# Attention weights split on chip, a denser first stage, and both routings with fewer passes

**Profile.** The page is one execution under the profiler, slowest core; times in us unless marked ns, Lnnn a source line. Parts: engine busy times, 40 slices in busy tenths (PEclk is TensorE's granted clock), DMA queues, the critical chain, the costliest instruction groups (busy, mean ns, idle before and its releaser), DMA issues.

```text
span 1325.5 us, 26369 instructions
## 1 busy us (share of the span) xinstructions
PE 1217.5 (92%) x10296; PEld 789.0 (60%) x10296; DVE 619.9 (47%) x1154; ACT 509.0 (38%) x1302; POOL 503.5 (38%) x407
## 2 busy tenths in 40 slices
PE   7998999999986889999999999999998999999970
PEld 5533777677664665655565565564435776777650
DVE  5994122222214767777677776633881222222120
ACT  2412111111111378888788878751212111111100
POOL 0043455555542373333233223000213555555543
PEclk8998999999998999999999999999998999999995
DMA  8899999999998944344534533331948999999977
GB/s 330 328 392 336 330 323 318 326 315 310 313 299 208 311 117 108 89 112 101 139 81 112 145 95 81 81 136 57 363 154 287 327 323 321 325 321 319 321 184 133
DMA packets 199450, 307.31 MB, mean 232 GB/s; under 512 B 21664, under 2 KB 120352, under 8 KB 199328
## 3 DMA queue, kind: packets, MB, share of 16 engines
q1 hardware_dynamic: 165712, 237.53, 55.6%
q0 software_dynamic: 23808, 57.69, 19.0%
q10 hardware_dynamic: 9808, 10.42, 2.4%
HBM read 222.47 MB, written 61.87 MB: 215 GB/s over the span
## 4 chain that ended last, share of the span: by engine, by line
PE 78%; DVE 8%; issue 4%; ACT 4%; DMA 3%; POOL 2%; SPq 0%; ACTq 0%; DVEq 0%; POOLq 0%
PE ps L376 23%; PE ps L392 13%; PE ps L441 5%; PE ps L484 4%; PE ps L472 4%; PE ps L452 4%; PE ps L359 4%; PE ps L498 4%; PE ps L427 2%; PE ps L286 2%; PE ps L324 2%; PE ps L323 2%; PE ps L535 2%; ACT ps L751 1%; PE ps L539 1%
## 5 line engine op out<-in xcount | busy, mean ns | idle before, releaser
L376 PE MATMUL ps<-bufT,gu 128*64 128x96 f32 x6144 | 307.7, 257 | 14.4 <-issue 13.4
L376 PEld LDWEIGHTS ps<-bufT,gu 128*64 128x64 f32 x6144 | 290.9, 174 | 29.8 <-issue 22.0
L1128 DVE TENSOR_REDUCE Mx<-ps 128x1 f32<-128x512 f32 x256 | 170.7, 684 | 76.1 <-PE ps L452 75.7
L751 ACT ACTIVATE ps<-ps,Mx 128x512 f32<-128x512 f32 x256 | 174.7, 684 | 38.8 <-DVE Mx L1128 38.2
L392 PE MATMUL ps<-wd,h 64*96 64x512 f32 x768 | 180.4, 602 | 3.2 <-DVE osb L1045 3.2
L1035 DVE TENSOR_TENSOR h<-sg,ps 128x288 f32<-128x288 f32 x64 | 29.1, 455 | 322.0 <-PE ps L376 290.8
L764 ACT ACTIVATE PT<-ps 128x512 f32<-128x512 f32 x256 | 158.2, 618 | 49.6 <-PE ps L472 47.1
L706 ACT COPY bufT<-ps 128x384 f32<-128x384 f32 x128 | 60.3, 476 | 290.7 <-PE ps L359 191.7
L1257 POOL DMA_INDIRECT buf<-xn_d,tok x128 | 129.9, 1015 | 99.5 <-issue 57.2
L1045 DVE TENSOR_SCALAR osb<-ps,gt 96x512 f32<-96x512 f32 x128 | 89.9, 742 | 135.0 <-PE ps L392 107.2
L452 PE MATMUL ps<-St 96*128 96x512 f32 x256 | 119.2, 483 | 8.8 <-ACT ps L751 6.2
(11 more groups left out here) (157 smaller groups left out, 1632.4 us busy)
## 6 DMA issues: line engine op xcount, KB each, us to landing
gu<-in_L_ffn_w_gate SPq DMA_DIRECT2D x128, 384.0 KB
gu<-in_L_ffn_w_up SPq DMA_DIRECT2D x128, 384.0 KB
wd<-in_L_ffn_w_down SPq DMA_DIRECT2D x192, 256.0 KB
St<-HL SPq DMA_DIRECT2D x186, 128.0 KB, 2.3
wqk<-wp_d SPq DMA_DIRECT2D x32, 512.0 KB, 5.3
xn_d<-XN SPq DMA_DIRECT2D x24, 256.0 KB, 3.8
X<-in_L_attn_X SPq DMA_DIRECT2D x4, 1024.0 KB, 10.8
ya_d<-X SPq DMA_DIRECT2D x4, 1024.0 KB, 19.0
```

Of the source, the lines that this page charges most:

```text
L376: t = e.matmul(bk[64 * k:64 * k + 64, CAP * j:CAP * j + CAP], gu[:, 2 * k + m, c, j:F:3], f.bufT[(2 * q + k) % 4][:, c, :], start=(c == 0) ...
L751: e.activation(bk, bk, ACT.Exp, bias=Mx[:, qt, hl:hl + 1], accum_out=Dn[:, qt, hl:hl + 1]).then_inc(a_den, 1)
L1128: e.tensor_reduce(Mx[:, qt, hl:hl + 1], bank((4, 5, 7)[n % 3]), AX, ALU.max, negate=True).then_inc(a_max, 1)
```

**Starting point.**

| what | us |
|---|---|
| median of 3 runs | 1324.22 |
| the profiled execution's own time | 1327.72 |
| its span | 1325.5 |
| TensorE (PE) busy | 1217.5 |
| VectorE (DVE) busy | 619.9 |
| ScalarE (ACT) busy | 509.0 |
| GpSimd (POOL) busy | 503.5 |

**Computes.**

```python
def _grouped_topk(logits, bias):                 # E=64 experts, G=8 groups, KG=4, K=6
    scores = jax.nn.sigmoid(logits)
    scores_b = scores + bias[None, :]
    gs = scores_b.reshape(-1, G, E // G)
    group_scores = jnp.sum(jax.lax.top_k(gs, 2)[0], axis=-1)
    gidx = jax.lax.top_k(group_scores, KG)[1]
    ...                                          # other groups' experts to -inf
    topk_ids = jax.lax.top_k(tmp, K)[1]
    topk_w = jnp.take_along_axis(scores, topk_ids, axis=-1)
    return topk_w / jnp.sum(topk_w, axis=-1, keepdims=True) * SCALE, topk_ids

def ffn(x):                                      # 2048 tokens of 512
    topk_w, topk_ids = _grouped_topk(x @ gate_w, bias)
    y = _routed_moe(x, topk_w, topk_ids, w_gate, w_up, w_down)   # at most 96 tokens each, F=192
    return y + jax.nn.silu(x @ ws_gate) * (x @ ws_up) @ ws_down

x = x + 0.5 * ffn(layernorm(x))
x = x + attention(layernorm(x))                  # its own layernorm, 16 heads, qkv = Xn @ W_in
x = x + 0.5 * ffn(layernorm(x))
```

**Change tried.** The weights of attention are no longer split at the start and kept in DRAM: the first unit's part and the value part are loaded raw during the last expert steps and split between experts and attention, and each later unit's part is loaded raw, copied on VectorE (j = 11) and subtracted on GpSimd (j = 12) of an earlier unit. The first stage takes its moments and square roots ahead of the tiles, loads the router's and shared weights between the input's groups, drops four filling matmuls and moves two of three shared products to an earlier place. In both routings the ranks of the eight groups come from 15 comparisons that have the tie rule in them, and the six best come from one `match_replace` with two padding columns of a large value. The shared expert's down products of two tiles share one pass: their 64-row remainders run side by side in two halves of the array.

```diff
-        wp_d = nc.dram_tensor("wp_d", [128, 2, 4, 3 * D], F32, kind="Internal").ap()
...
+        qk0 = at("qk0", 35 * KB, [128, 4, 2, 128])
+        v0 = at("v0", 39 * KB, [128, 4, D])
+        qkr = at("qkr", AW + 4 * KB, [128, 4, 2, 128])
...
-        def pe_shared_down(e, f, gq, js=range(4)):
-            for j in js:
-                i = 4 * gq + j
-                if i >= 2:
+        def pe_shared_down(e, f, gq, pairs=(0, 1)):
+            h = f.hTs[gq % 2]
+            for r in pairs:
+                i = 4 * gq + 2 * r
+                a, b = slice(256 * r, 256 * r + 128), slice(256 * r + 128, 256 * r + 256)
+                if i:
                     e.wait_ge(f_shc, 16 * f.n + i - 1)
                 else:
                     e.wait_ge(f_xT, 16 * f.n + NT)
                 e.wait_ge(f_hs, 4 * f.n + gq + 1)
-                h = f.hTs[gq % 2]
-                e.matmul(bank(i % 2), h[:, 0, 128 * j:128 * j + 128], f.wsd[:, 0, :], start=True, stop=False)
-                e.matmul(bank(i % 2), h[0:64, 1, 128 * j:128 * j + 128], f.wsd[0:64, 1, :], start=False, stop=True).then_inc(f_dn, 1)
+                e.matmul(bank(0), h[:, 0, a], f.wsd[:, 0, :], start=True, stop=False, skip_group_check=True)
+                if i:
+                    e.wait_ge(f_shc, 16 * f.n + i)
+                e.matmul(bank(0), h[0:64, 1, a], f.wsd[0:64, 1, :], start=False, stop=True, tile_position=(0, 0),
+                         skip_group_check=True).then_inc(f_dn, 1)
+                e.matmul(bank(1), h[64:128, 1, b], f.wsd[64:128, 1, :], start=True, stop=False, tile_position=(64, 0),
+                         skip_group_check=True)
+                e.matmul(bank(1), h[:, 0, b], f.wsd[:, 0, :], start=False, stop=True, skip_group_check=True).then_inc(f_dn, 1)
...
-            pe_shared_up(e, f, 0, (2,) if f.n else (1, 2))
+            pe_shared_up(e, f, 0, (2,))
             pe_shared_up(e, f, 1)
-            pe_shared_up(e, f, 2)
+            pe_shared_up(e, f, 2, (0, 1))
             pe_keys(e, f)
+            pe_shared_up(e, f, 2, (2,))
             pe_shared_down(e, f, 0)
...
-                if g < 2:
-                    pe_warm(e, 2)
-                if g == 2:
-                    pe_shared_up(e, f1, 0, (0,))
+                if g == 0:
+                    pe_shared_up(e, f1, 0, (0, 1))
...
+        def act_first_weights(e):
+
+            e.wait_ge(f_d, E)
+            e.wait_ge(s_wqk, 32)
+            e.copy(wqk[:, 0, :, :, :], qk0[:, :, :, :]).then_inc(w_hi, 1)
+            e.wait_ge(s_wv, 16)
+            e.copy(wv[0][:, :, :], v0[:, :, :]).then_inc(w_hi, 1)
...
-            for g in range(4):
-                act_root(e, f1, g)
-                for i in range(4 * g, 4 * g + 4):
-                    act_tile(e, f1, i)
-                    if i in (5, 8, 10):
-                        act_cast(e, (5, 8, 10).index(i))
+            act_root(e, f1, 0)
+            for i in range(4):
+                act_tile(e, f1, i)
+            act_root(e, f1, 1)
+            act_root(e, f1, 2)
+            for i in range(4, 8):
+                act_tile(e, f1, i)
+            act_root(e, f1, 3)
+            for i in range(8, 12):
+                act_tile(e, f1, i)
+            e.preload_act_table(ACT.Sigmoid)
+            for i in range(12, 16):
+                act_tile(e, f1, i)
             act_route(e, f1)
             act_experts(e, f1)
+            act_first_weights(e)
             for r in range(2):
...
+        def dve_first_weights(e):
+
+            e.wait_ge(w_hi, 1)
+            e.tensor_tensor(wqk[:, 1, :, :, :], qk0[:, :, :, :], wqk[:, 0, :, :, :].bitcast(F32), ALU.subtract).then_inc(w_lo, 1)
+            e.wait_ge(w_hi, 2)
+            e.tensor_tensor(wv[1][:, :, :], v0[:, :, :], wv[0][:, :, :].bitcast(F32), ALU.subtract).then_inc(w_lo, 1)
+
+        def dve_weights(e, u):
+
+            e.wait_ge(s_wqk, 32 * u + 32)
+            e.tensor_copy(wqk[:, 0, :, :, :], qkr[:, :, :, :]).then_inc(w_hi, 1)
...
-            ga = G3.unsqueeze(2).to_broadcast([128, NT, NG, NG])
-            gb = G3.unsqueeze(3).to_broadcast([128, NT, NG, NG])
-
-            def r4(ap):
-                return ap.rearrange("p i (g j) -> p i g j", j=NG)
-
-            e.wait_ge(f_step, 21 * f.n + 7)
-            e.tensor_tensor(r4(P1), ga, gb, ALU.is_gt)
-            e.tensor_tensor(r4(P2), ga, gb, ALU.is_equal).then_inc(f_step, 1)
-            e.wait_ge(f_step, 21 * f.n + 8)
-            e.tensor_tensor(P2, P2, cE(C_LM), ALU.mult).then_inc(f_step, 1)
-            e.wait_ge(f_step, 21 * f.n + 9)
-            e.tensor_tensor(P1, P1, P2, ALU.add).then_inc(f_step, 1)
-            e.wait_ge(f_step, 21 * f.n + 10)
+
+            def above(g, j, k):
+                return P1[:, :, NG * g + j:NG * g + k], G3[:, :, j:k], G3[:, :, g:g + 1].to_broadcast([128, NT, k - j])
+
+            e.wait_ge(f_step, 15 * f.n + 7)
+            for g in range(NG):
+                if g:
+                    e.tensor_tensor(*above(g, 0, g), ALU.is_ge)
+                t = e.tensor_tensor(*above(g, g, NG), ALU.is_gt)
+            t.then_inc(f_step, 1)
+            e.wait_ge(f_step, 15 * f.n + 8)
             e.tensor_reduce(rank, grp(P1), AX, ALU.add).then_inc(f_step, 1)
             dve_shared_mul(e, f, 0)
-            e.wait_ge(f_step, 21 * f.n + 11)
+            e.wait_ge(f_step, 15 * f.n + 9)
             e.tensor_scalar(msk, rank, float(KG), None, ALU.is_lt).then_inc(f_step, 1)
-            e.wait_ge(f_step, 21 * f.n + 12)
+            e.wait_ge(f_step, 15 * f.n + 10)
             e.tensor_scalar(neg, msk, BIG, -BIG, ALU.mult, ALU.add).then_inc(f_step, 1)
-            e.wait_ge(f_step, 21 * f.n + 13)
-            e.tensor_tensor(grp(P1), s8, neg.unsqueeze(2).to_broadcast([128, 128, 8]), ALU.add).then_inc(f_step, 1)
-
-            e.wait_ge(f_step, 21 * f.n + R_MASK)
+            e.wait_ge(f_step, 15 * f.n + 11)
+            e.tensor_tensor(PM[:, :, 0:E].rearrange("p i (g j) -> p i g j", j=8), s8.rearrange("p (i g) j -> p i g j", g=NG),
+                            neg.rearrange("p (i g) -> p i g", g=NG).unsqueeze(3).to_broadcast([128, NT, NG, 8]), ALU.add)
+            e.memset(PM[:, :, E:E + 2], BIG).then_inc(f_step, 1)
+
+            e.wait_ge(f_step, 15 * f.n + R_MASK)
             for i in range(NT):
-                t = e.max(f.V8[:, i, :], P1[:, i, :])
+                t = e.max(f.V8[:, i, :], PM[:, i, :])
             t.then_inc(f_step, 1)
-            e.wait_ge(f_step, 21 * f.n + R_V8)
-            e.tensor_tensor(P3, P1, bE(f.V8[:, :, K - 1]), ALU.is_gt).then_inc(f_step, 1)
+            e.wait_ge(f_step, 15 * f.n + R_V8)
             for i in range(NT):
-                t = e.max_index(f.I8[:, i, :], f.V8[:, i, :], P1[:, i, :])
+                t = e.match_replace(PM[:, i, :], f.V8[:, i, :], PM[:, i, :], MARK)
             t.then_inc(f_step, 1)
+            e.wait_ge(f_step, 15 * f.n + R_REP)
+            e.scalar_tensor_tensor(out=P1, in0=PM[:, :, 0:E], scalar=MARK, in1=bE(cst[:, C_TK:C_TK + 16]),
+                                   op0=ALU.is_equal, op1=ALU.add).then_inc(f_step, 1)
             dve_shared_mul(e, f, 1)
-            e.wait_ge(f_step, 21 * f.n + 17)
-            e.tensor_copy(f.i6[:, :], f.I8[:, :, K - 1]).then_inc(f_step, 1)
-            e.tensor_tensor(SEL, P1, bE(f.V8[:, :, K - 1]), ALU.is_equal)
-            e.wait_ge(f_step, 21 * f.n + 18)
-            e.tensor_tensor(P2, cE(C_IE), bE(f.i6[:, :]), ALU.is_le).then_inc(f_step, 1)
-            e.wait_ge(f_step, 21 * f.n + 19)
-            e.tensor_tensor(P2, P2, SEL, ALU.mult).then_inc(f_step, 1)
-            e.wait_ge(f_step, 21 * f.n + R_EQ)
-            e.wait_ge(f_pst, 5 * f.n + R_REST)
-            e.scalar_tensor_tensor(out=P1, in0=P2, scalar=float(T), in1=W, op0=ALU.mult, op1=ALU.add).then_inc(f_step, 1)
...
+                    if j == 11 and u + 3 < NU:
+                        dve_weights(e, u + 3)
...
         def dve(e):
+            for i in range(4):
+                dve_moments(e, f1, i)
+            dve_root(e, f1, 0)
             for g in range(4):
                 for i in range(4 * g, 4 * g + 4):
-                    dve_moments(e, f1, i)
-                dve_root(e, f1, g)
-                for i in range(4 * g, 4 * g + 4):
                     dve_tile(e, f1, i)
-            for c in range(3):
-                dve_rest(e, c)
+                for k in {0: (1, 2), 1: (3,)}.get(g, ()):
+                    for i in range(4 * k, 4 * k + 4):
+                        dve_moments(e, f1, i)
+                    dve_spread(e, f1, k)
+                if g < 3:
+                    dve_root(e, f1, g + 1, False)
             dve_route(e, f1)
             dve_experts(e, f1)
+            dve_first_weights(e)
...
         def pool_route(e, f):
-            SC, SB, P1, P2, SEL, W, P3 = [r[:, :, :] for r in f.R]
-            tk = cst[:, C_TK:C_TK + 16].unsqueeze(2).to_broadcast([128, NT, E])
-            e.wait_ge(f_step, 21 * f.n + R_GT)
```

(143 more changed lines are left out.)

15 lines of the change are left out of this document (5 added, 10 removed).

**Effect.** Run time went up by 0.57%.

The changed kernel has a median of 1333.11 us over 11 runs (1329.5 to 1337.03), against 1325.14 for the kernel before over 11 runs. The ratio is 1.0057, with a 95% interval of 1.0041 to 1.0073: it is slower by about 8 us, where 26 us less had been forecast. So the two profiled times are only 1.0 us apart (1.4 in their spans) where the medians are 8.0 apart; in which stage the other 7 us lie is not shown.

The account below looks back on a forecast made before the run. TensorE was taken to be busy nearly throughout the expert stages and attention, with VectorE setting the start ahead of them; 8 + 9.5 + 9.4 + 1 - 2 = 26 us less gave 1298 us, range 1287 to 1309.

Parts of the forecast that it names:

- Routing begins near 41: 8 us: First stage: last normalised tile ends near 36 us, TensorE follows in 3, so routing begins near 41 instead of 48.99: 8 us.
- Fewer passes and shorter waits in the two routings, 9.5 and 9.4 us: Routings: 7.4 us less VectorE work each; first adds 2.1 of exposed subtraction (9.5), second about 2 of waiting (9.4).
- Three down products for four take 2 us off the second routing's wait: Second routing: a quarter fewer down products cut about 2 us of VectorE's 3.1 us wait for TensorE before the token list.
- Less traffic keeps the expert ring fuller, 1 us: First expert stage: some 9 MB less moved before the first experts should keep their ring fuller, perhaps 1 us gained.
- The splitting fits into idle time in attention, 2 us lost: Attention, 15 units: VectorE copy of 1.2 us and GpSimd subtraction of about 2.6 fit between two projections; 2 us lost overall.
- The rival in the prediction: Attention: 1.9 us of splitting exposed in each of 15 units brings back 28 us, giving 1327 us; chance of slower 0.03.

**Why the prediction was wrong.**

The main cause of the measured outcome is one wait in the first stage. The first routing stood still for 21.8 us until the last four normalised tiles were stored, because the changed issue order put their stores behind weights for the expert ring and copies of the input. With the stores put ahead of both, and nothing else changed, the kernel took 1318.2 us where the changed kernel beside it took 1333.5: 15.3 us, and the sign of the result turned, to 0.6% faster than the kernel before. The second cause is nearly as large: with the per-unit splitting of attention's weights left out as well, the kernel took 1304.4, another 13.8 us less.

- **"Routing begins near 41: 8 us."** This is the step that failed. The work of VectorE was counted rightly: the last tile was forecast near 36 us and ended at 36.9. But what starts the routing was taken to be the logits alone. The routing's first instruction also waits for the stores of tiles 12 to 15, whose buffers it overwrites, and the transfers issued ahead of those stores were not added up. The stores were issued from 45.9 us on and the last landed near 58.4, and the routing began at 58.65, 9.7 us later than before. With the stores ahead it began at 43.9, which is still 3 us later than forecast: behind the last tile the turning, the logits and the sigmoid took 7.6 us, and 5 had been allowed.
- **Fewer passes and shorter waits in the two routings, 9.5 and 9.4 us.** The totals were nearly right, in part by luck. The first routing's stretch to the token lists fell by 8.5 us, from 67.1 to 58.7, and the second's by 9.8, from 68.7 to 58.9. In the second, VectorE's busy time fell by 6.7 us (60.75 to 54.07) where 7.4 had been forecast, and its waits by 3.1 where 2 had been. The fifteen comparisons took 2.2 us against an estimate of 2.6, and the replacing search cost about 0.3 us more than the index search had.
- **Three down products for four take 2 us off the second routing's wait.** That wait fell by 1.3 us, from 3.1 to 1.8. The other 1.8 us of waiting that went had not been forecast; most of it is an earlier wait of 1.6 us for the shared expert's products.
- **Less traffic keeps the expert ring fuller, 1 us.** Not shown either way. The first expert stage took 283.5 us before, and 281.2 and 283.1 in two executions of the changed kernel.
- **The splitting fits into idle time in attention, 2 us lost.** This step failed too, by 11 us. Attention went from 502.9 to 515.7 us. With the splitting left out of all units but the first it took 502.1, and with VectorE's copy kept and GpSimd's subtraction left out, 503.7: the subtraction holds nearly all of it. It was priced well, 2.37 us against 2.6, but the slot it goes to was not looked at. Ahead of one of the first units GpSimd works through eight residual additions and a memset, 12.1 us in one piece, and the subtraction came behind them; TensorE waited 5.9 us for it, and then ran its first matmuls at a granted clock of 0.50 (2.04 us for four instead of 1.09). In the kernel before, GpSimd was idle for only 0.85 us between this work and the next unit's. Moving the additions behind the subtraction won only 3.1 us, since they then held up the next unit's rotation.
- **The rival in the prediction**, that the copies on VectorE delay the row maxima in each of 15 units and bring 28 us back. Its total, 1327 us, was near, and its mechanism was not there: the copies cost 1.6 us over all units. They took a median of 0.68 us and not the 1.2 that had been assumed.

The two misses make 28.5 us, 17.7 in the first stage and 10.8 in attention. The spans of the profiled executions are 1.4 us apart where 26 less had been forecast, a gap of 27.4, so the two misses account for it there; the medians have some 7 us more, and no stage was found for these. With both causes removed the kernel took 22.7 us less than the kernel before beside it, where the steps of the forecast other than the splitting add up to 28. Of the 5 us between, 3.8 are that the first routing then began at 44.8 us and not at 41.

**What to carry to other kernels.**

Where a stage begins with a wait that guards a reused buffer, add up what stands in the queue ahead of the transfer it waits for; shortening the work before that wait may only lengthen the wait, and a prefetch without a near deadline belongs behind it. The idle share of an engine over a stage (GpSimd was idle for 70% of attention before the change) does not tell whether there is room in the place where new work goes: look at that engine's timeline in the very slot, above all in the first rounds, where setup work is stacked, and ask what both orders would delay. Where an edit returns little although its wait has gone, follow the chain of waits again before dropping the theory.

**What the runs showed of the hardware.**

- VectorE's copy from float32 to the matmul's rounded float32, 1024 columns, took a median of 0.68 us, where its two-input passes over 1024 columns took 1.22. One of the fifteen took 1.19 us: the one that ran while GpSimd worked through its eight additions. In the two kernels with those additions moved behind the subtraction the longest of the fifteen took 0.69 us, and in the other four profiled executions with these copies 1.17 to 1.19, so the slow copy goes with running beside those additions. VectorE's passes that read matmul results (row maxima, copies of V) kept their 0.68 to 0.69 us beside them.
- In fifteen comparisons issued back to back, two whose columns make up 128 took 0.27 to 0.29 us from start to start, against 0.21 for one of 128 columns: the second of two pieces cost about 0.07 us.
- A weight transfer of 384 KB took up to 2.60 us only to be issued (at 50.0 us in the changed kernel, with a DMA share of 1.05 from 44 to 59 us), and 0.38 to 0.47 us from 60.8 to 62.7, where the share was 1.06. So a full share alone does not make the issue slow; what does was not tested.
- Filling the DMA engines ahead of an expert stage that also fills them did not shorten or lengthen that stage: from its first expert matmul to attention's first matmul it took 281.2 to 284.1 us in all eight profiled executions, whether it began at 117 or at 132 us.
